# Latent attention heads: three banks for turned weights, one bank for values, sums turned in a score bank, and an earlier join

**Profile.** How to read it: one execution, slowest core, us unless ns; L and a number is a source line. 1 busy time by engine, 2 the same in 40 slices (tenths; PEclk the granted TensorE clock), 3 DMA queues, 4 the chain that set the end, 5 groups by cost and what they waited for, 6 DMA issues and landing times. The chain is left out here.

```text
span 1286.2 us, 22336 instructions
## 1 busy us (share of the span) xinstructions
PE 1167.0 (91%) x7132; PEld 969.7 (75%) x7132; DVE 786.0 (61%) x1872; ACT 700.7 (54%) x1519; POOL 355.0 (28%) x353
## 2 busy tenths in 40 slices
PE   5979999999998889998989998879999987998898
PEld 3537787777777789996879998757777766885687
DVE  3757787777877455654435665577777865336521
ACT  3546776777776245553325554448888875323122
POOL 2653332213300310000000001216767735332122
PEclk9999999999999989998999999989999997998799
DMA  4200000000000500000000000010010200000000
GB/s 159 74 22 4 18 21 19 7 20 17 20 3 16 169 33 0 0 1 1 1 25 1 0 0 3 1 49 18 17 34 17 82 2 27 1 1 11 1 1 33
DMA packets 12877, 29.83 MB, mean 23 GB/s; under 512 B 2448, under 2 KB 7872, under 8 KB 12160
## 3 DMA queue, kind: packets, MB, share of 16 engines
q1 hardware_dynamic: 11568, 27.86, 7.1%
q10 hardware_dynamic: 1232, 0.98, 0.3%
HBM read 23.36 MB, written 1.11 MB: 19 GB/s over the span
## 5 line engine op out<-in xcount | busy, mean ns | idle before, releaser
L941 DVE TENSOR_REDUCE a_negmax<-a_ps_s 128x1 f32<-128x128 f32 (+7 forms) x128 | 95.8, 748 | 51.4 <-PE a_ps_s L797 50.2
L888 ACT ACTIVATE a_pt_h<-h_ps_first 128x512 fp32r<-128x512 f32 (+1 forms) x192 | 86.4, 486 | 57.1 <-PE h_ps_first L806 57.1
L966 DVE TENSOR_TENSOR a_pt_l<-h_ps_first,a_pt_h 128x512 fp32r<-128x512 f32 (+1 forms) x192 | 100.5, 550 | 20.0 <-ACT a_pt_h L888 17.3
L2043 ACT ACTIVATE f_w_l<-c_ps_t 128x512 fp32r<-128x512 f32 x144 | 86.1, 598 | 38.6 <-PE c_ps_t L1974 32.4
L876 ACT ACTIVATE g_space<-a_ps_s,a_negmax 128x128 f32<-128x128 f32 (+7 forms) x128 | 95.1, 743 | 15.8 <-DVE a_negmax L941 13.6
L2173 POOL TENSOR_TENSOR f_w2f_l<-g_space,f_w_l 128x512 fp32r<-128x512 f32 x67 | 85.6, 1289 | 58.3 <-ACT g_space L2050 57.9
L66 PE MATMUL m_ps_b<-m_w_h,m_xt_h 128*128 128x352 f32 (+1 forms) x288 | 99.5, 346 | 2.0 <-DVE m_xt_l L1303 2.0
L806 PE MATMUL h_ps_first<-g_ident,g_space 128*128 128x128 f32 x576 | 85.5, 275 | 15.9 <-DVE a_pt_l L966 15.9
L67 PE MATMUL m_ps_b<-m_w_l,m_xt_h 128*128 128x352 f32 (+1 forms) x288 | 94.8, 329 | 0.0
L68 PE MATMUL m_ps_b<-m_w_h,m_xt_l 128*128 128x352 f32 (+1 forms) x288 | 94.5, 328 | 0.0
L1281 ACT ACTIVATE m_silu<-m_ps_b 128x176 f32<-128x176 f32 x144 | 43.9, 316 | 91.6 <-PE m_ps_b L68 90.8
(11 more groups left out here) (377 smaller groups left out, 3535.3 us busy)
## 6 DMA issues: line engine op xcount, KB each, us to landing
a_wh<-wh SPq DMA_DIRECT2D x8, 576.0 KB, 3.7
g_space<-a_rows SPq DMA_DIRECT2D x16, 256.0 KB, 3.8
f_w_h<-c_qq SPq DMA_DIRECT2D x14, 256.0 KB, 3.6
g_space<-w SPq DMA_DIRECT2D x8, 397.0 KB, 5.0
c_qq<-w SPq DMA_DIRECT2D x1, 2048.0 KB, 8.5
mr_w_raw<-w SPq DMA_DIRECT2D x1, 1536.0 KB, 9.3
g_X<-x SPq DMA_DIRECT2D x1, 1024.0 KB, 5.8
g_space<-wb SPq DMA_DIRECT2D x1, 1024.0 KB, 4.7
```

Of the source, the lines that this page charges most:

```text
L888: act.activation(pt_h[:, lt.row(u) + k0:lt.row(u) + k1, i % 2 * P:(i % 2 + 1) * P], ps_t[:, lt.slot(s, job), 0:(k1 - k0) * P].rearrange("p ...
L941: v.tensor_reduce(negmax[:, i % lt.SLOTS_P:i % lt.SLOTS_P + 1], ps_s[:, i % 2].rearrange("p a c -> p (a c)")[:, 0:(q + 1) * P], AX, ALU.ma ...
L966: v.tensor_tensor(pt_l[at], ps_t[:, lt.slot(s, job), 0:(k1 - k0) * P].rearrange("p (k c) -> p k c", c=P), pt_h[at].bitcast(F32), ALU.subtr ...
L2043: act.activation(p_h[t % nj.SLOTS_P], bank, ACT.Exp).then_inc(high_done, 1)
```

**Starting point.**

| | us |
|---|---|
| median of 3 runs | 1290.27 (1281.76 to 1293.56) |
| the profiled execution, its time | 1287.96 |
| its span | 1286.2 |
| TensorE busy (matmul) | 1167.0 (91%) |
| VectorE busy | 786.0 (61%) |
| ScalarE busy | 700.7 (54%) |
| GpSimd busy | 355.0 (28%) |
| mean granted TensorE clock | 0.968 of full speed |

**Reference program.**

```python
qf = concatenate([q_pass, q_rot])            # 128 + 64 columns a head
kf = concatenate([k_pass, k_rot])
scores = einsum('bqhd,bkhd->bhqk', qf, kf) * scale
scores = where(tril(ones((T, T))), scores, finfo.min)
p = softmax(scores, axis=-1)
o = einsum('bhqk,bkhd->bqhd', p, v)
o = o.reshape(B, T, H * D_V) @ Wo
```

**Change tried.**

- The turned weights go round three banks instead of two: the two of `ps_first` and a new one, `ps_t2`.
- `ps_u` shrinks from two banks to one, whose halves take turns; the values of a unit now wait until the unit before it is joined, not the one before that.
- The row sums are turned into a bank of the score buffer that is not in use then (`ps_sums`), without a wait on `slot_free`; the scores of tile 8 of the next pair wait until VectorE has read them.
- ScalarE's `result` comes ahead of `high_part` of the same step, and VectorE's `joined` ahead of `low_part`.

```diff
     SLOTS_P = 4
-    SLOTS_T = 2
+    SLOTS_T = 3
...
-    def slot(self, s, job):
-        return (s + job) % self.SLOTS_T
+    def slot_wait(self, n, job):
+
+        before = job - self.SLOTS_T
+        if isinstance(n, int) and n == 0 and before < 0:
+            return self.AHEAD + before + 1
+        return self.freed(n, before) if before >= 0 else self.freed(n - 1, self.NG + before)
+
+    def slot(self, job):
+        return (self.AHEAD + job) % self.SLOTS_T
...
-        ps_t = g.ps_first
-        ps_u = b.ps("ps_u", [P, 2, 512])
+        ps_t2 = b.ps("ps_t2", [P, 512])
+        ps_t = [g.ps_first[:, 0, :], g.ps_first[:, 1, :], ps_t2[:]]
+        ps_u = b.ps("ps_u", [P, 2, 2 * P])
+        ps_sums = ps_s[0:NTL, 0, lt.FREE_BANK, 0:P]
...
+                if i == NT // 2 and not (isinstance(n, int) and n == 0):
+                    pe.wait_ge(slot_free, lt.freed(n - 1, lt.NG))
...
-                    job = lt.group_job[last, i, j]
-                    pe.wait_ge(slot_free, lt.freed(n, job) - lt.SLOTS_T)
+                    job = lt.g_off[i] + j
+                    if not (first and job == 0):
+                        pe.wait_ge(slot_free, lt.slot_wait(n, job))
...
-            def turn_sums(n, s, last):
-                job = lt.sums_job[last]
-                pe.wait_ge(slot_free, lt.freed(n, job) - lt.SLOTS_T)
-                pe.transpose(ps_t[0:NTL, lt.slot(s, job), 0:P], wsum[:, s, :], g.ident[:]).then_inc(turned, 1)
+            def turn_sums(s):
+                pe.transpose(ps_sums, wsum[:, s, :], g.ident[:]).then_inc(turned, 1)
...
-                if not (first and u < 2):
-                    pe.wait_ge(u_kept, NU * n + u - 1)
+                if not (first and u == 0):
+                    pe.wait_ge(u_kept, NU * n + u)
...
-                    high_part(n, s, i, first, last)
                     if i % 2 and i > 1:
                         result(n, i // 2 - 1, first)
                     elif i == 1 and not first:
                         result(n - 1, NU - 1, False)
+                    high_part(n, i, first)
...
-                v.reciprocal(rows_s, ps_t[0:NTL, lt.slot(s, job), 0:P]).then_inc(slot_free, 1)
+                v.reciprocal(rows_s, ps_sums).then_inc(slot_free, 1)
...
-                    low_part(n, s, i, last)
                     if i % 2 and i > 1:
                         joined(n, i // 2 - 1)
                     elif i == 1 and not first:
                         joined(n - 1, NU - 1)
+                    low_part(n, i)
```

More of the change, by code:

```diff
@@ L667, in __init__ @@
         self.NG = self.g_off[-1]
[L668 to L676, removed]
+        self.TURNS = self.NG + 1
         self.AHEAD = 2
@@ L680, in __init__, with tile_turned, tile_freed @@
             assert all(len(self.GROUPS[k]) == 1 for k in (i + 2, i + 4))
-        assert self.JOBS % 2 == 1 and self.SLOTS_T == 2 and self.NTL % self.SLOTS_P == 0
+        assert self.NG % self.SLOTS_T == 0 and self.NTL % self.SLOTS_P == 0
     def count(self, n, job):
-        return self.JOBS * n + job + 1
+        return self.TURNS * n + job + 1
     def freed(self, n, job):
         return self.AHEAD + self.count(n, job)
-    def slot(self, s, job):
-        return (s + job) % self.SLOTS_T
[L694 to L698, removed]
+    def slot_wait(self, n, job):
[5 more added lines that the diff above has]
+        return (self.AHEAD + job) % self.SLOTS_T
+    def tile_turned(self, n, i):
+        return self.count(n, self.g_off[i + 1] - 1)
+    def tile_freed(self, n, i):
+        return self.freed(n, self.g_off[i + 1] - 1)
     def row(self, u):
@@ L759, in spread @@
             def spread(n, first, last):
-                sp.wait_ge(slot_free, lt.freed(n, lt.sums_job[last]))
+                sp.wait_ge(slot_free, lt.freed(n, lt.NG))
                 if not first:
@@ L798, in scores, with turn, values @@
                                   start=False, stop=True).then_inc(scores_done, 1)
-            def turn(n, s, i, last):
+            def turn(n, i, first):
                 pe.wait_ge(exp_done, NTL * n + i + 1)
                 for j, (k0, k1) in enumerate(lt.GROUPS[i]):
-                    job = lt.group_job[last, i, j]
-                    pe.wait_ge(slot_free, lt.freed(n, job) - lt.SLOTS_T)
+                    job = lt.g_off[i] + j
+                    if not (first and job == 0):
+                        pe.wait_ge(slot_free, lt.slot_wait(n, job))
                     for k in range(k0, k1):
-                        mm = pe.transpose(ps_t[:, lt.slot(s, job), (k - k0) * P:(k - k0 + 1) * P],
+                        mm = pe.transpose(ps_t[lt.slot(job)][:, (k - k0) * P:(k - k0 + 1) * P],
                                           p[:, i % lt.SLOTS_P, k * P:(k + 1) * P], g.ident[:])
                     mm.then_inc(turned, 1)
-            def turn_sums(n, s, last):
-                job = lt.sums_job[last]
-                pe.wait_ge(slot_free, lt.freed(n, job) - lt.SLOTS_T)
-                pe.transpose(ps_t[0:NTL, lt.slot(s, job), 0:P], wsum[:, s, :], g.ident[:]).then_inc(turned, 1)
-            def values(n, u, first, last):
+            def turn_sums(s):
+                pe.transpose(ps_sums, wsum[:, s, :], g.ident[:]).then_inc(turned, 1)
+            def values(n, u, first):
                 head, q = lt.TILES[2 * u]
                 pe.wait_ge(turned_hi, NG * n + lt.g_off[2 * u + 2])
-                pe.wait_ge(slot_free, lt.tile_freed(n, 2 * u + 1, last))
-                if not (first and u < 2):
-                    pe.wait_ge(u_kept, NU * n + u - 1)
+                pe.wait_ge(slot_free, lt.tile_freed(n, 2 * u + 1))
+                if not (first and u == 0):
+                    pe.wait_ge(u_kept, NU * n + u)
                 if first and u == 0:
@@ L846, in pair @@
                         scores(n + 1, 1 - s, i + 2 - NTL, False)
-                    turn(n, s, i, last)
+                    turn(n, i, first)
                     if i % 2 == 0:
                         if i > 0:
-                            values(n, i // 2 - 1, first, last)
+                            values(n, i // 2 - 1, first)
                         elif not first:
-                            values(n - 1, NU - 1, False, False)
+                            values(n - 1, NU - 1, False)
                     if i in lt.QUERIES_AT and not last:
@@ L856, in pair @@
                         queries(n + 1, half)
-                turn_sums(n, s, last)
+                turn_sums(s)
             pe.wait_ge(g.loaded_const, 16 * g.N_CONST)
@@ L864, in _, with exponential @@
             double_pairs(pe, pair)
-            values(NP - 1, NU - 1, False, True)
+            values(NP - 1, NU - 1, False)
         @block.scalar
         def _(act):
-            def exponential(n, s, i, first, last):
+            def exponential(n, s, i, first):
                 _, q = lt.TILES[i]
@@ L872, in exponential @@
                 if i >= lt.SLOTS_P:
-                    act.wait_ge(turned, lt.tile_turned(n, i - lt.SLOTS_P, last))
+                    act.wait_ge(turned, lt.tile_turned(n, i - lt.SLOTS_P))
                 elif not first:
-                    act.wait_ge(turned, lt.tile_turned(n - 1, i - lt.SLOTS_P + NTL, False))
+                    act.wait_ge(turned, lt.tile_turned(n - 1, i - lt.SLOTS_P + NTL))
                 act.activation(p[:, i % lt.SLOTS_P, 0:(q + 1) * P],
@@ L879, in exponential, with high_part @@
                                accum_out=wsum[:, s, i:i + 1]).then_inc(exp_done, 1)
-            def high_part(n, s, i, first, last):
+            def high_part(n, i, first):
                 u = i // 2
@@ L885, in high_part @@
                 for j, (k0, k1) in enumerate(lt.GROUPS[i]):
-                    job = lt.group_job[last, i, j]
+                    job = lt.g_off[i] + j
                     act.wait_ge(turned, lt.count(n, job))
                     act.activation(pt_h[:, lt.row(u) + k0:lt.row(u) + k1, i % 2 * P:(i % 2 + 1) * P],
-                                   ps_t[:, lt.slot(s, job), 0:(k1 - k0) * P].rearrange("p (k c) -> p k c", c=P),
+                                   ps_t[lt.slot(job)][:, 0:(k1 - k0) * P].rearrange("p (k c) -> p k c", c=P),
                                    ACT.Copy).then_inc(turned_hi, 1)
@@ L918, in pair @@
                         result(n - 1, NU - 1, False)
+                    high_part(n, i, first)
                     if i + 2 < NTL:
-                        exponential(n, s, i + 2, first, last)
+                        exponential(n, s, i + 2, first)
                     elif not last:
-                        exponential(n + 1, 1 - s, i + 2 - NTL, False, None)
+                        exponential(n + 1, 1 - s, i + 2 - NTL, False)
             act.activation(q_h[HALVES[0], 0, 0, :], g.qrt[HALVES[0], 0, :], ACT.Copy).then_inc(q_hi, 1)
@@ L926, in _ @@
             for half in range(2):
-                high(0, 0, half, ps_t[:, half, :], True)
+                high(0, 0, half, ps_t[half], True)
```

(23 more changed lines are left out.)

**Effect.**

| | before | after |
|---|---|---|
| median of 20 runs, us | 1286.76 (1280.91 to 1293.56) | 1292.93 (1287.38 to 1300.87) |
| span of the profiled execution, us | 1286.2 | 1288.4 |
| mean granted TensorE clock | 0.968 | 0.968 |
| from one turning of the sums to the next, us | 40.08 | 40.82 |

What follows compares the result with a forecast made beforehand. TensorE sets the pace in the latent heads, so at most its 25.75 us of idle time can be won; 2.5 (sums) + 11 (turns) + 1 (orders), about 15 us, gives 1275 us, range 1265 to 1286.

Steps and rivals of the forecast that it cites:

- the turned sums: At the end of a pair: of the sums' wait of about 1.0 us only 0.3 is won, 2.5 us over eight pairs.
- the third bank: At turns behind large tiles: one more job of lead; some 11 of 15.9 us of waits go, the rest moves to values.
- the new orders: Copy (0.38 us) and sum (0.43) ahead of splits that wait anyway: they fill idle time, another 1 us on TensorE.
- One bank for the values adds no wait: At the values: the sum freeing their bank now stands before the low part they await, so no wait is added.
- The forecast's way to the other side: Copy and sum wait for values, holding up low parts by 0.4 us in each of 64 units: 1300 us.
- slower: Outcome for the whole kernel's time, chance 0.05; faster by over 1% had 0.57, within 1% 0.38.

**Why the prediction was wrong.**

The forecast was 15 us less, 1275 us (from 1290.27), made up of 2.5 us from the turned sums, 11 from the third bank and 1 from the new orders; the time rose by 5.9 us instead (1286.76 to 1292.93 as medians of 20 runs). Below, "interval" is the time from one turning of the sums to the next, in which one of the eight pairs of heads is worked: 40.08 us before, 40.82 after.

- **The step that failed: the copy and the sum of a unit "come ahead of splits that wait for a later turn anyway, so they fill idle time", worth 1 us.** With only these two orders changed, the kernel took 1.0102 of the time before, 13 us more, and the interval grew from 40.08 to 42.06 us. The copy on ScalarE was harmless: alone it took 0.20 us off the interval. So the loss lies with the sum on VectorE. The forecast had looked at the end of a pair, and there it holds: VectorE stands idle 0.65 us ahead of the low part, and with the orders alone the wait at the turning of the sums stayed at 0.98 us. It doesn't hold at the large tiles 6 and 14, where the turns stand. There VectorE comes from the maximum of a tile two ahead (1.22 us for 1024 columns). When it ends, in the kernel with the new orders, the unit's copy has been done for more than 1 us and the turned weights lie ready. The 0.41 us sum, which comes next on VectorE, pushes the low part back by about as much, and with it the bank that the next turn needs and the values that need the low part: with the orders alone the turns of tiles 6 and 14 waited 1.22 and 1.48 us in place of 0.90.
- **The main cause of the measured outcome is the duration of that sum, which the change puts into the chain that TensorE waits for.** With the sum cut to 16 columns (0.16 us in place of 0.41) and every bank, wait and order of the change kept, the interval fell from 40.82 to 39.41 us and the time from 1.0046 to 0.9948 of before. It is then 6.7 us faster than the kernel before, less than half of the forecast's 15; the 0.16 us that are left of the sum still stand in the chain. This kernel leaves part of the result out, so it shows the price and is no version to use.
- **The third bank was worth about what was said, measured beside the new orders.** The forecast had 11 us from shorter waits of the turns. With the change in full but two turned banks, the interval is 41.96 us; the third bank takes 1.14 us off it, about 9 us over the stage, and the turns' waits fall from 25.3 to 14.9 us. Against the 15.9 us before the change this hardly shows, because the late low parts had lengthened the waits first. What a third bank would give without the new orders no run shows.
- **The turned sums were right in mechanism and size.** The forecast said that 0.3 of their 1.0 us would be won and the rest move to the values, 2.5 us in all. With this part alone the interval fell by 0.29 us, 2.3 us over eight pairs (the time, 0.9983, can't tell it from none).
- **"One bank for the values adds no wait" counted the early sum as free, and it is not.** The one bank forces the sum ahead of the values, wherever it stands on VectorE. With the old orders back and the one bank kept, the kernel took 1.0060 of the time, and the values waited 15.7 us in the stage for the sum itself. Two banks gave the sum a unit of slack, in which it could stand behind the low part. So the cost of the sum is part of the price of the third turned bank, which took its place from the values. How much one bank costs beyond the early sum is not separated: going from the new orders alone to the new orders with one bank for values and moved sums took the interval from 42.06 to 41.96 us. It holds two changes that may offset each other.

The Trainium skill states the rule behind that wait (page "PSUM — Partial Sum Buffer", section "PSUM bank collisions raise a hardware error"): TensorE writing and another engine reading one bank in the same 32 partitions at once is an error even for other columns, so access is to be guarded by bank and not by address. No run here shows such a collision; what the runs show is the price of the guard.

The kernels lead from before to after in three steps: +1.98 us a pair (new orders), -0.10 (one bank for values and moved sums on top), -1.14 (third bank), which is +0.74. The forecast's way to the other side had named the mechanism, low parts held up by 0.4 us, but gave "slower" a chance of only 0.05 (within 1%, where the time came out, had 0.38) and charged the delay to all 64 units, about 25 us. It acts only where TensorE waits for the low part or just misses waiting, and cost 13 us by the time and 16 by the length of the stage.

The kernel with the whole change on two turned banks took a further 0.5% of time that its interval does not show. Why is open; that time carries none of the above.

**What to carry to other kernels.**

Moving a short instruction ahead of a wait is free only if the engine reaches that wait early. Look at the row before it on the same engine: here VectorE came late, from a long maximum, and the wait had already been met. Eight sums a pair, 3.3 us, moved ahead of the low parts cost TensorE 2.0 us. Look also at the idle time ahead of that row: VectorE stood idle for 1.00 us before the maximum of tile 7 in the changed kernel, and the copy that the sum needs was done 0.29 us before the maximum began. An order with the sum ahead of the maximum is worth a try; no run here has it. When a buffer is split to give a bank to another, ask which waits lose their slack: the third turned bank won 9 us, and the sum that the shared values bank puts ahead of the values cost more. And take a gain that is a wait only after asking what the next instruction waits for; seven tenths of the sums' wait moved to their neighbour.

**What the runs showed of the hardware.**

A sum over 64 partitions took 0.41 us for 256 columns and 0.16 us for 16, so the short one still cost 0.16 us, more than a third: shrinking such an instruction sixteenfold saved 0.25 us. And idle time in the rows understates a delay behind turns, since the modelled ends of matmuls overlap the start of a wait: with the orders alone the values of the first unit of a pair started 0.4 us later, while the wait shown before them was 0.16 us. The listed waits of TensorE in the stage (without the 5.2 us ahead of its first scores) add up to 25.1 us before the change and 26.3 after, while the stage grew by 5.1 us. So measure a delay from start to start of the same step, and use the waits to find where it lies.
